# Self attention of a fused block: the position bias added by VectorE on the way out of PSUM instead of by TensorE in PSUM

### What does this kernel compute?

```python
def attn(x, W_attn, W_proj):                 # x is (16, 64, 256), after a layernorm
    q, k, v = split(einsum('btc,fc->btf', x, W_attn), 3)      # 16 heads of 16
    scores = einsum('bhqd,bhkd->bhqk', q, k) * scale
    rel = pos[None, :] - pos[:, None]
    bias = slopes[:, None, None] * rel[None, :, :]
    bias = where(pos[None, :] <= pos[:, None], bias, -inf)
    att = softmax(scores + bias[None], axis=-1)
    y = einsum('bhqk,bhkd->bhqd', att, v).transpose(0, 2, 1, 3).reshape(b, t, c)
    return einsum('bto,co->btc', y, W_proj)
```

### What does the change do?

The matmuls with the doubled identity go, and with them the identity, its load, and GpSimd's preparation of the table in two parts. The products of queries and keys now start each PSUM region themselves. VectorE's softmax has three operations a tile in place of two: it adds the bias table (SBUF) to the scores (PSUM) and writes the sum to E in SBUF; it takes the maximum of E; it subtracts the maximum from E in place. TensorE may overwrite the score banks after the first of the three, where it waited for the second of two before.

```diff
--- before.py
+++ after.py
@@ -68,7 +68,6 @@
         "c_rank": (FE - np.arange(FE, dtype=np.float32)).reshape(1, FE),
         "c_ident": np.eye(P, dtype=np.float32),
         "c_alibi": np.concatenate([alibi, alibi]).astype(np.float32),
-        "c_ident2": (part[:, None] % TQ == part[None, :] % TQ).astype(np.float32),
         "c_parity": (part[:, None] // DK % 2 == np.arange(2)[None, :]).astype(np.float32),
     }
 
@@ -914,9 +913,6 @@
     oT = part_of(2 * KT * P).rearrange("p (r m q) -> p r m q", r=2, m=KT)
     wproj = part_of(KT * DM).rearrange("p (k n) -> p k n", k=KT)
     w = s["a_w"] = sb("a_w", [P, KT, 3 * DM], F32)
-    alibiR = sb("a_alibiR", [P, H * TQ], F32R)
-    ident2 = sb("a_ident2", [P, P], F32)
-    ident2R = sb("a_ident2R", [P, P], F32R)
     parity = sb("a_parity", [P, 2], F32)
     xn = sb("a_xn", [P, 2, DM], F32)
     xs = sb("a_xs", [P, 4, KT, P], F32)
@@ -933,7 +929,7 @@
 
     w_in, alibi_in, small_in, wproj_in, sel_in = sem("w_in"), sem("alibi_in"), sem("small_in"), sem("wproj_in"), sem("sel_in")
     s["qkw_in"], s["gate_in"] = sem("qkw_in"), sem("gate_in")
-    zeroed, alibi_hi, alibi_lo, ident2_ready = sem("a_zeroed"), sem("a_alibi_hi"), sem("a_alibi_lo"), sem("a_ident2_ready")
+    zeroed = sem("a_zeroed")
     n1, n1_log, xn_ready = sem("a_n1"), sem("a_n1_log"), sem("a_xn_ready")
     uses_full = sem("a_uses_full")
     xs_ready, qk_out, v_out = sem("a_xs_ready"), sem("a_qk_out"), sem("a_v_out")
@@ -986,7 +982,6 @@
             cross["spent"](sp)
             sp.dma_start(w[:, :, :], d["aWT"].rearrange("(k p) f -> p k f", p=P)).then_inc(w_in, 16)
             sp.dma_start(parity[:, :], d["c_parity"]).then_inc(small_in, 16)
-            sp.dma_start(ident2[:, :], d["c_ident2"]).then_inc(small_in, 16)
         elif n == 1:
             sp.dma_start(alibi, d["c_alibi"]).then_inc(alibi_in, 16)
         else:
@@ -1026,13 +1021,6 @@
             pool.tensor_tensor(xL[:, :, n * P:n * P + P], xs2[:, n % 2, :, :], xH[:, :, n * P:n * P + P].bitcast(F32), ALU.subtract)\
                 .then_inc(xl_ready, 1)
         pool.memset(VB[:, :, :, :, :], 0.0).then_inc(zeroed, 1)
-        pool.wait_ge(small_in, 32)
-        pool.tensor_copy(ident2R[:, :], ident2[:, :]).then_inc(ident2_ready, 1)
-        pool.wait_ge(alibi_in, 16)
-        pool.tensor_copy(alibiR[:, :], alibi).then_inc(alibi_hi, 1)
-        pool.wait_ge(alibi_hi, 1)
-        pool.tensor_tensor(alibiR[64:128, :], alibi[64:128, :], alibiR[64:128, :].bitcast(F32), ALU.subtract).then_inc(alibi_lo, 1)
-        pool.wait_ge(alibi_lo, 1)
         norm_rows(0)
         for step in range(STEPS):
             if has(step - 2) and step - 2 != NT - 1:
@@ -1092,7 +1080,7 @@
                 if n >= 2:
                     act.wait_ge(s_full, n - 1)
                 if n == 0:
-                    act.wait_ge(small_in, 32)
+                    act.wait_ge(small_in, 16)
                 full(act, ("QK", n))
                 act.activation(qs[:, n % 2, :, :].rearrange("p m q -> p (m q)"), bank(("QK", n))[:, 0:DM], ACT.Copy, scale=DK ** -0.5)\
                    .then_inc(qk_out, 1)
@@ -1102,7 +1090,7 @@
                                    scale=parity[:, h:h + 1]).then_inc(qk_out, 1)
             if has(step - 1):
                 n = step - 1
-                act.wait_ge(e_step, 2 * n + 2)
+                act.wait_ge(e_step, 3 * n + 3)
                 e = E[:, n % 2, :, :].rearrange("p h k -> p (h k)")
                 act.activation(e, e, ACT.Exp).then_inc(p_ready, 1)
             if has(step - 2) and step - 2 != NT - 1:
@@ -1151,12 +1139,17 @@
         def softmax(n):
             scores = psA.rearrange("p s (h k) -> p s h k", k=TQ)
             v.wait_ge(s_full, n + 1)
-            v.tensor_reduce(mx.rearrange("p (s h) -> p s h", s=4), scores, AX.X, ALU.max).then_inc(e_step, 1)
-            v.wait_ge(e_step, 2 * n + 1)
+            if n == 0:
+                v.wait_ge(alibi_in, 16)
             if n >= 2:
                 v.wait_ge(uses_full, place[("T1", n - 2)] + 1)
-            v.tensor_tensor(E[:, n % 2, :, :].rearrange("p (s h) k -> p s h k", s=4), scores,
-                            mx.rearrange("p (s h) -> p s h", s=4).unsqueeze(3).to_broadcast([P, 4, 4, TQ]), ALU.subtract).then_inc(e_step, 1)
+            e = E[:, n % 2, :, :].rearrange("p (s h) k -> p s h k", s=4)
+            v.tensor_tensor(e, scores, alibi.rearrange("p (s h k) -> p s h k", s=4, k=TQ), ALU.add).then_inc(e_step, 1)
+            v.wait_ge(e_step, 3 * n + 1)
+            v.tensor_reduce(mx[:, :], E[:, n % 2, :, :], AX.X, ALU.max).then_inc(e_step, 1)
+            v.wait_ge(e_step, 3 * n + 2)
+            v.tensor_tensor(E[:, n % 2, :, :], E[:, n % 2, :, :], mx[:, :].unsqueeze(2).to_broadcast([P, H, TQ]), ALU.subtract)\
+             .then_inc(e_step, 1)
 
         def sums(n):
             v.wait_ge(p_ready, n + 1)
@@ -1255,21 +1248,16 @@
         def scores(n):
             r = n % 2
             if n == 0:
-                pe.wait_ge(ident2_ready, 1)
-                pe.wait_ge(alibi_lo, 1)
                 cross["scores_free"](pe)
             if n:
-                pe.wait_ge(e_step, 2 * n)
+                pe.wait_ge(e_step, 3 * n - 2)
             pe.wait_ge(qk_out, 3 * n + 3)
-            for strip in range(4):
-                pe.matmul(psA[:, strip, :], ident2R[:, :], alibiR[:, strip * DM:strip * DM + DM], start=True, stop=False,
-                          skip_group_check=True)
             for m in range(KT):
                 for strip in range(4):
                     rows = slice(32 * strip, 32 * strip + 32)
                     for b in range(2):
                         mm = pe.matmul(psA[tok_rows(b), strip, m * P:m * P + P], qs[rows, r, m, b * TQ:b * TQ + TQ],
-                                       kbd[rows, r, m, b, :, :].rearrange("p h k -> p (h k)"), start=False, stop=True,
+                                       kbd[rows, r, m, b, :, :].rearrange("p h k -> p (h k)"), start=True, stop=True,
                                        skip_group_check=True)
             mm.then_inc(s_full, 1)
         for step in range(STEPS):
@@ -1282,7 +1270,7 @@
                 if step == 0:
                     cross["last_use"](pe, "D" if kind == "X" else "Y")
             if step == NT + 2:
-                pe.wait_ge(e_step, 2 * NT)
+                pe.wait_ge(e_step, 3 * NT)
                 beside()
     s["att_loads"], s["att_act_norms"], s["att_dve_norms"] = sp_loads, lambda act: act_norms(act, 0), dve_norms
     return sp_program, pool_program, act_program, dve_program, pe_program
```

### What does the profiler show before the change?

One profiled execution on the slowest core, in us unless ns is written; L12 is line 12 of the kernel. 1 busy time (PEld: TensorE's weight loads), 2 busy tenths in 40 slices (PEclk: granted clock), 3 DMA queues, 4 the chain that ended last, 5 costly groups with the idle time before them and its releaser, 6 DMA issues.

```text
span 1327.3 us, 35996 instructions
## 1 busy us (share of the span) xinstructions
PE 1284.1 (97%) x14446; PEld 1108.2 (83%) x14446; DVE 972.0 (73%) x2503; ACT 824.9 (62%) x1549; POOL 639.9 (48%) x507
## 2 busy tenths in 40 slices
PE   8999999999999999999999999979999999999997
PEld 6688988988888898898888887768788888888885
DVE  8767677677676667657767754779888888888888
ACT  5367767767767767777777676756644444444443
POOL 4643333443443434343344213643376777777764
PEclk9999999999999999999999999999999999999999
DMA  5153233224223323323322234100101101110000
GB/s 163 49 132 79 68 79 86 76 63 85 78 71 94 80 65 85 79 67 80 85 72 66 67 81 166 64 1 1 64 1 64 64 21 44 64 64 1 1 1 32
DMA packets 70949, 86.47 MB, mean 65 GB/s; under 512 B 18448, under 2 KB 58112, under 8 KB 69504
## 3 DMA queue, kind: packets, MB, share of 16 engines
q1 hardware_dynamic: 70416, 84.04, 23.2%
q10 hardware_dynamic: 368, 0.14, 0.0%
HBM read 54.78 MB, written 3.15 MB: 44 GB/s over the span
## 4 chain that ended last, share of the span: by engine, by line
PE 78%; DVE 10%; issue 5%; POOL 3%; ACT 3%; DMA 0%; SPq 0%; POOLq 0%; ACTq 0%; DVEq 0%
PE ps L1847 12%; PE ps L1814 11%; PE ps L368 11%; PE ps L377 8%; PE ps L434 8%; PE ps L383 7%; PE ps L419 7%; PE ps L420 6%; DVE kHL L499 3%; POOL f_acc L1673 1%; ACT kHL L459 1%; PE ps L390 1%; PE ps L302 1%; PE ps L1826 1%; PE ps L400 1%
## 5 line engine op out<-in xcount | busy, mean ns | idle before, releaser
L487 ACT ACTIVATE pT<-ps,mcols 128x512 f32<-128x512 f32 (+1 forms) x416 | 310.0, 777 | 95.8 <-PE ps L420 55.6
L553 POOL TENSOR_TENSOR cL<-ctx,cH 128x1024 fp32r<-128x1024 f32 (+2 forms) x63 | 120.5, 1913 | 432.0 <-ACT cH L446 408.4
L499 DVE TENSOR_TENSOR kHL<-ps,kHL 64x512 fp32r<-64x512 f32 (+2 forms) x256 | 146.6, 573 | 173.8 <-ACT kHL L459 169.1
L508 DVE CUSTOM_DVE_ANT_0 ps<-ps,mneg 128x512 f32<-128x512 f32 (+1 forms) x384 | 232.1, 650 | 36.5 <-PE ps L383 34.0
L419 PE MATMUL ps<-qh,kHL 128*128 128x256 f32 (+1 forms) x832 | 219.6, 286 | 0.2
L420 PE MATMUL ps<-q,k 128*128 128x256 f32 (+1 forms) x832 | 215.0, 281 | 0.0
L383 PE MATMUL ps<-kHL,qh 128*128 128x512 f32 (+2 forms) x512 | 176.2, 375 | 8.5 <-issue 5.7
L1719 ACT ACTIVATE f_part<-ps,f_gate 128x256 f32<-128x256 f32 x256 | 107.9, 473 | 110.8 <-PE ps L1847 99.0
L1673 POOL TENSOR_TENSOR f_acc<-f_acc,f_part 128x512 f32<-128x512 f32 x128 | 165.8, 1296 | 13.9 <-ACT f_part L1719 13.8
L1739 DVE SCALAR_TENSOR_TENSOR f_vh<-ps,f_gate,f_vh 128x128 f32<-128x128 f32 x448 | 157.2, 351 | 20.4
L459 ACT ACTIVATE kHL<-ps 64x512 fp32r<-64x512 f32 (+2 forms) x256 | 127.8, 499 | 57.3 <-PE ps L368 52.9
(11 more groups left out here) (212 smaller groups left out, 2864.1 us busy)
## 6 DMA issues: line engine op xcount, KB each, us to landing
k<-kHL SPq DMA_DIRECT2D x192, 128.0 KB, 2.4
ctx<-in_ctxT SPq DMA_DIRECT2D x32, 512.0 KB, 4.5
vraw<-in_vw SPq DMA_DIRECT2D x8, 1024.0 KB, 5.2
oraw<-in_ow SPq DMA_DIRECT2D x8, 1024.0 KB, 7.2
ctx<-in_ctxT SPq DMA_DIRECT2D x16, 321.0 KB, 3.4
ctx<-in_ctxT SPq DMA_DIRECT2D x16, 256.0 KB, 3.9
m<-in_mask SPq DMA_DIRECT2D x16, 200.1 KB, 3.9
qkw<-in_qkT SPq DMA_DIRECT2D x1, 2048.0 KB, 7.5
```

The costliest lines, as they stand in the source:

```text
L487: act.activation(pT[0:kw, g % PTR, c], psS[0:kw, u % 3, :], ACT.Exp, bias=s["mcols"][0:kw, 1, t, b:b + 1], scale=s["mcols"][0:kw, 0, t, b: ...
L499: v.tensor_tensor(kHL[par][other, 2 * i + g, k0:k0 + w], bank(n)[rows, 0:w], kHL[par][rows, 2 * i + g, k0:k0 + w].bitcast(F32), ALU.subtra ...
L508: v.tensor_tensor_reduce(bank(n)[:, 0:w], bank(n)[:, 0:w], bias, 1.0, -3e38, ALU.add, ALU.max, mx[:, par, i, c:c + 1]).then_inc(maxed, 1)
```

### How fast was the old version?

| | |
|---|---|
| time, median of 3 | 1328.14 us (1327.81 to 1329.05) |
| profiled execution | 1329.07 us, its span 1327.3 us |
| mean granted clock of TensorE | 0.994 of full speed |
| busy, share of the span: TensorE | 97% |
| VectorE | 73% |
| ScalarE | 62% |
| GpSimd | 48% |
| stretch 800 to 900 us, busy us: TensorE, VectorE, ScalarE, GpSimd | 87.19, 65.88, 61.71, 49.90 |

### What did the forecast say?

Between about 810 and 890 us, loops between engines were taken to set the pace, no engine being full. 2.4 + 1.2 + 1.5, near 5 us, with nothing back from TensorE, gave 1333.0 us, range 1329.2 to 1337.0.

### What happened to the run time?

Change in run time: +0.46%.

The kernel is slower: 1334.53 us (median of 5, 1332.77 to 1335.14) against 1328.14 us, a ratio of 1.0046, 95% interval 1.0035 to 1.0057. That is 6.4 us, between 4.6 and 7.6. The profiled execution took 1334.53 us, with a span of 1332.7 us against 1327.3.

What follows compares the result with a forecast made beforehand.

Steps and rivals of the forecast that it cites:

- The matmuls were worth nothing: TensorE before the O matmuls: the four bias matmuls' 0.47 us a tile, 3.8 us, falls into its wait for ScalarE.
- The start and the end: Tiles 0, 1 and 7: no slack for VectorE's third pass; 2.4 us at the start, 1.2 us at the end.
- In mid-stage this fits: Middle tiles: VectorE's third pass, 1.23 us a tile, fits the 1.8 us of slack between subtraction and exponential.
- The subtraction against GpSimd: Several tiles: GpSimd's scaling of the weights may hold up the all-SBUF subtraction by 0.5 to 1.4 us; 1.5 us charged.

### Why was the prediction right, with two of its steps mis-sized and one cost unseen?

The change made the kernel slower by 6.4 us (1328.14 to 1334.53, between 4.6 and 7.6), and by 4.9 us (4.0 to 7.3) when measured again on another chip; about 5 us had been forecast. The main cause is VectorE's third pass over a tile's scores, 1.22 us, at those tiles where the exponential has to wait for it. With the third pass put in and the four bias matmuls of TensorE kept, the kernel was 6.3 us slower (4.1 to 7.3); with the matmuls taken out and no third pass, it was not slower (0.4 us faster by the medians).

The pass costs most where the pipeline fills and drains. Put into tiles 0, 1 and 7 alone, the change's way of adding the bias cost 3.8 us (2.3 to 5.6); put into the five tiles between, 1.8 us (0.9 to 3.3). The profiles of these two kernels have one stretch each in which TensorE's clock fell, at 1.40 and 1.54 us, so the two numbers are not the price of the pass alone.

**The matmuls were worth nothing: right.** The forecast said that their 0.47 us a tile, 3.8 us in all, would fall into TensorE's wait for ScalarE. With the matmuls taken out and nothing else (the bias left out), the kernel took 1327.78 us against 1328.22, a ratio of 0.9995 (0.9987 to 1.0004). Its profile shows 0.47 us won before the first exponential and nothing in any tile behind it. TensorE was 97% busy over the whole program, but in this stage it waited 0.94, 1.10 and 0.82 us before the products of weights and values (the O matmuls) of three tiles, and after the change 1.60, 1.66 and 1.28 us.

**The start and the end: right in place, and near in size.** Forecast were 2.4 us in tiles 0 and 1 and 1.2 us at tile 7. Measured between the starts of the exponentials, the way to tile 0 grew by 0.71 us (9.45 to 10.16), as about 0.4 us between VectorE's end and the exponential took up a part, and as VectorE could begin 0.16 us earlier without the matmuls; that from tile 0 to 1 grew by 1.24 (4.98 to 6.22). Together this is 1.95 us. The step to tile 7 grew by 1.87 us, of which the stretch behind it gave back 0.61: 1.26 us.

**"In mid-stage this fits": wrong in one tile.** The slack of 1.8 us had been read from tile 4. In tile 3 of the kernel before, VectorE ended at 837.54 us and the exponential began at 838.39, so 0.85 us were free for a pass of 1.25. The lines of tiles 0 and 3 before, subtraction and exponential:

```profile
817.50 1.22 DVE L1158 TENSOR_TENSOR f_pT<-ps,a_mx 128x1024 f32<-128x1024 f32 x1
819.14 1.07 ACT L1107 ACTIVATE f_pT<-f_pT 128x1024 f32<-128x1024 f32 x1
...
836.31 1.23 DVE L1158 TENSOR_TENSOR f_pT<-ps,a_mx 128x1024 f32<-128x1024 f32 x1
838.39 1.07 ACT L1107 ACTIVATE f_pT<-f_pT 128x1024 f32<-128x1024 f32 x1
```

The step from tile 2 to 3 grew by 0.44 us, and by 0.44 to 0.46 in every kernel that had the third pass there.

**The subtraction against GpSimd: right in kind, too large.** Forecast were 1.5 us. In the trace of the change the subtraction, whose operands now both lie in SBUF, took 1.84 us in place of 1.22 in tiles 6 and 7, and beside that of tiles 4 and 5 GpSimd's scaling of the weights took 2.89 us in place of 1.90. Only tile 6 cost the stage anything, 0.41 us. The 0.62 us of tile 7 came back behind it, and what GpSimd lost was hidden. With the sums written back to PSUM no subtraction was over 1.23 us, and the step of tile 6 was back at 7.86 us; the kernel took 1333.04 us, a ratio of 1.0031 (1.0021 to 1.0040), which is not clear of the change's 1.0046 (1.0035 to 1.0057). The Trainium skill, "SBUF — State Buffer", in "SBUF: two separate sides", says that a VectorE operation with two SBUF inputs and a GpSimd operation that reads SBUF exclude each other, the one that starts first going on and the other blocked. This case's traces agree: 0.10 us ahead, VectorE kept its 1.22 us; 0.14 us behind, in the kernel with the matmuls kept, it took 2.84 us. VectorE's addition, with one operand in PSUM, never took over 1.23 us.

**TensorE's clock: not foreseen.** The step from tile 3 to 4 grew by 1.58 us (8.23 to 9.81), all of it behind the start of the O matmuls: from there to the exponential of tile 4 it took 5.31 us in place of 3.72. The O matmuls took 0.91 us in place of 0.65, and the 16 matmuls of the queries and keys 3.38 in place of 2.05. Between 844 and 850 us the granted clock was 0.72 where before it had been 1.00, and for the 1.5 us from 846.13 it was 0.50, that is, 1.2 GHz. In the 6 us ahead of these O matmuls TensorE had been busy for 4.20 us and had stood idle for the last 1.66; before the change it had been busy for 4.91 us there, had stood idle for 1.10, and the clock stayed. The Trainium skill, "TensorE: Matmul & The Clock Gate", "What's actually happening", has the clock follow how busy TensorE has lately been; the traces of this tile agree in that direction.

What brings the clock down is not settled. It fell at this tile in four profiles, all of which had the matmuls gone and the third pass in that tile, and stayed in the other four. But two other profiles have the same 3.51 us of work in the 6 us ahead of the O matmuls behind tile 1's exponential and the same 2.19 us of waiting there: it fell in the kernel with three passes in tiles 0, 1 and 7 alone (the 16 matmuls took 3.46 us, and the step 1.40 us more), and it stayed in the kernel with the matmuls kept (2.05 us). What differs lies further back, among it the bias matmuls of tiles 0 and 1, which the first of these kernels leaves out. So the missing matmuls may be the reason, but this isn't shown; the kernel before, which has them all, fell too, between 874 and 880 us (0.72).

What it costs in the time is known roughly. Executions of one kernel differ with the mean granted clock: with the sums written back to PSUM, 1333.00 to 1333.44 us at 0.989 or 0.990 against 1330.74 to 1331.85 at 0.991 or 0.992; with three passes in the five middle tiles, 1331.99 to 1333.87 us at 0.988 to 0.990 against 1328.93 to 1330.83 at 0.992 to 0.994. Where in the program the clock fell is known for the profiled execution alone. The kernel with the matmuls kept and the clock full in this stage was no faster than the change (1334.47 us); its trace lost 1.13 us in the next step to a subtraction that came 0.14 us behind GpSimd.

The sum by the trace of the change: third pass 0.71 + 1.24 + 0.44 + 1.26 = 3.65 us, clock 1.58, GpSimd 0.41, together 5.64 of the 5.62 us by which the stage grew. The forecast had 3.6, nothing and 1.5. So its total came near in part by luck: the clock, which it didn't have, stands about where it had put too much on GpSimd. This split is read from profiles. The timed runs bear out that the third pass is the cause and that the matmuls were worth nothing, and can't resolve the two smaller terms.

### What carries over to other kernels?

Work taken from an engine that waits anyway bought nothing here, however busy that engine was over the whole program: look at what ends its wait in the stage in question. Work put on an engine with slack in the steady state is still paid for where the pipeline fills and drains, so read the slack of every tile, the first, the last and the tightest, not that of one. When an operation moves from PSUM to SBUF operands on VectorE, look at what GpSimd does at that moment; here about 0.1 us decided which of the two waited. And before an experiment is read as the price of one thing, look at the granted clock in its profile and in each of its executions.

### What did the runs show of the hardware?

- A pass of VectorE over 128x1024 f32 took 1.22 us, as maximum, addition or subtraction, and from PSUM or SBUF alike (1.16 to 1.24 us where GpSimd didn't hold it up).
- Two near equal kernels lost a race in opposite ways: VectorE 0.10 us ahead made GpSimd's 1.90 us into 2.89, and GpSimd 0.14 us ahead made VectorE's 1.22 us into 2.84.
- The granted clock over 809 to 896 us was 0.98 before, 0.94 after and 1.00 in the kernel that kept the four matmuls a tile beside the same three passes, in one profile each. After 3.51 us of work in 6 us, with 2.19 us of waiting at their end, the clock fell in one kernel and stayed in another.
- Executions of one kernel differed with the clock: with the sums written back to PSUM, those with a mean of 0.989 or 0.990 took 1333.00 to 1333.44 us, and those with 0.991 or 0.992 took 1330.74 to 1331.85 us.
